# Loading the first experts' weights during the second layer, and routing the last sequence before its shared expert

**Trace summary.** The page is one execution under the profiler, slowest core; times in us unless marked ns, Lnnn a source line. Parts: engine busy times, 40 slices in busy tenths (PEclk is TensorE's granted clock), DMA queues, the critical chain, the costliest instruction groups (busy, mean ns, idle before and its releaser), DMA issues. The chain is left out here.

```text
span 1711.7 us, 25299 instructions
## 1 busy us (share of the span) xinstructions
PE 1353.3 (79%) x8844; PEld 961.7 (56%) x8844; DVE 1051.0 (61%) x2389; ACT 804.9 (47%) x1706; POOL 336.5 (20%) x380
## 2 busy tenths in 40 slices
PE   4889999999998826999943998978979888519910
PEld 3657566666665415888831555655656555318810
DVE  4666776776775422333331677887797888507767
ACT  0455555555556502222200778777777788103300
POOL 0000100101000024555320000320321311326610
PEclk8999999999999967999976769889789888659965
DMA  4000011000100104333201122232232240139777
GB/s 164 5 27 32 24 45 32 19 31 24 45 27 19 45 18 141 121 126 118 76 14 36 27 64 72 74 103 67 79 91 48 77 113 12 32 131 291 235 223 229
DMA packets 140873, 135.05 MB, mean 79 GB/s; under 512 B 58945, under 2 KB 124934, under 8 KB 138569
## 3 DMA queue, kind: packets, MB, share of 16 engines
q1 hardware_dynamic: 125244, 88.46, 17.8%
q0 software_dynamic: 14928, 40.40, 7.0%
q10 hardware_dynamic: 576, 4.58, 0.7%
HBM read 78.89 MB, written 62.96 MB: 83 GB/s over the span
## 5 line engine op out<-in xcount | busy, mean ns | idle before, releaser
L1534 ACT ACTIVATE wide<-wide,negm 124x371 bf16<-124x371 bf16 x384 | 208.1, 632 | 3.4 <-DVE negm L1631 3.4
L758 DVE TENSOR_REDUCE negm<-ps 128x3 f32<-128x1113 f32 x128 | 168.1, 1314 | 53.8 <-PE ps L486 53.6
L644 ACT ACTIVATE pT<-ps 128x384 f32<-128x384 f32 x306 | 139.5, 491 | 124.4 <-PE ps L505 123.7
L1524 ACT CAST wide<-ps 124x372 bf16<-124x372 f32 x384 | 156.6, 492 | 53.8 <-PE ps L1369 52.9
L1631 DVE TENSOR_REDUCE negm<-wide 124x3 f32<-124x1113 bf16 x128 | 166.8, 1303 | 7.1 <-ACT wide L1524 7.0
L503 PE MATMUL ps<-wide 99*128 99x384 bf16 x384 | 127.8, 333 | 12.8 <-ACT pT L644 10.5
L1382 PEld LDWEIGHTS ps<-cb,wide 124*124 124x124 bf16 (+1 forms) x1152 | 88.8, 153 | 53.7 <-issue 29.8
L1382 PE MATMUL ps<-cb,wide 124*124 124x124 bf16 (+1 forms) x1152 | 111.1, 245 | 8.1 <-DVE qr L1642 3.8
L379 POOL DMA_INDIRECT slots<-xg,slotu x96 | 96.0, 1000 | 96.3 <-DVE slotu L1729 68.6
L1640 DVE COPY qr<-ps 124x744 bf16<-124x744 bf16 x128 | 68.8, 537 | 73.2 <-PE ps L1382 73.0
L483 PE MATMUL ps<-wide 96*128 96x371 bf16 x384 | 105.7, 325 | 7.0 <-DVE negm L758 4.9
(11 more groups left out here) (309 smaller groups left out, 2835.0 us busy)
## 6 DMA issues: line engine op xcount, KB each, us to landing
wide<-parts SPq DMA_DIRECT2D x23, 640.0 KB, 5.0
wide<-w_expert SPq DMA_DIRECT2D x32, 384.0 KB, 4.0
slots<-cin SPq DMA_DIRECT2D x8, 1060.0 KB, 5.3
big<-slots SPq DMA_DIRECT2D x32, 265.0 KB, 4.2
parts<-zero SPq DMA_DIRECT2D x32, 256.0 KB
raw<-qkv_flat SPq DMA_DIRECT2D x24, 184.5 KB
halves<-xg SPq DMA_DIRECT2D x8, 512.0 KB
parts<-zero SPq DMA_DIRECT2D x32, 115.0 KB
```

The source lines that it names most:

```text
L644: act.activation(probs0[x % PROBS][:, t, :], ps[:, 3 + c % 2, 0:SP], ACT.Exp, scale=SCALE).then_inc(s_exp, 1)
L758: dve.tensor_reduce(negm[:, :, h], ps[:, 0:3, 0:S], AX, ALU.max, negate=True).then_inc(s_max, 1)
L1524: act.copy(rounded[:, x % 2, j, :], ps[0:HP, SCORED[j], 0:HQ]).then_inc(s_rnd, 1)
L1534: act.activation(probs[:, x % 2, j, 0:S], rounded[:, x % 2, j, 0:S], ACT.Exp, bias=negm[0:HP, j, x % H:x % H + 1], scale=1.0).then_inc(s_e ...
```

**Starting point.**

| What | us |
|---|---|
| Runs: median (lowest to highest of 3) | 1718.45 (1715.9 to 1719.53) |
| The profiled execution, its own time | 1713.49 |
| Its span in the trace | 1711.7 |
| PE busy in the span | 1353.3 (79%) |
| DVE busy | 1051.0 (61%) |
| ACT busy | 804.9 (47%) |
| POOL busy | 336.5 (20%) |

**Reference program.**

```python
h = h + _L1_attn_ref(_layernorm(h, axis=-1), ...)
# _L1_ffn_ref on the normed h:
logits = x @ gate_w.T
probs = jax.nn.softmax(logits, axis=-1)
topk_w, topk_idx = jax.lax.top_k(probs, K)          # K = 4 of E = 32
topk_w = topk_w / jnp.sum(topk_w, axis=-1, keepdims=True)
...
buf = jnp.zeros((E, C + 1, h), x.dtype).at[e_s, slot].set(x[t_s])
gu = jnp.einsum('ech,ehi->eci', buf[:, :C], w_gate_up)
expert_out = jnp.einsum('eci,eih->ech', _silu_and_mul(gu), w_down)
...
shared = _silu_and_mul(x @ shared_w_gate_up) @ shared_w_down
return (routed + shared).reshape(b, s, h)
```

**Modification.** Two things are done. First, the weights of experts 0 to 4 are no longer loaded at the start of the expert block: SP issues one of these loads in each of the steps 0 to 4 of the second layer, behind the `raw` loads and before the zeros, with a semaphore of their own (`s_early`). The places of the experts in `wide` are turned by three (`room`), so that experts 0 to 4 lie in the places 3 to 7. At the start of the expert block SP waits for the dispatch transfers at once, and then issues the row loads with the weights of experts 5, 6 and 7 between them. PE waits for `s_early` before its first instruction of the block. Second, for the last sequence alone, ACT's Exp of the routing stands before its Tanh of the shared expert, and DVE's `choose` before the two instructions that form `sw` and `sT`.

```diff
+EARLY = 5
...
+        we = wide[:, :].bitcast(F32)[:, 0:GROUP * WE_COLS].rearrange("p (i n) -> p i n", i=GROUP)
+
+        def room(e):
+            return we[:, (e + GROUP - EARLY) % GROUP, :]
...
+                    if 0 <= step < EARLY:
+                        sp.dma_start(room(step), w_expert[step, :, :]).then_inc(s_early, 16)
                     if here(step):
                         for k in range(TOPK):
...
+                    if slot == 10 and r == NB - 1:
+                        act.wait_ge(s_pr, NB)
+                        act.activation(pr, pr, ACT.Exp).then_inc(s_re, 1)
                     if slot == 10 and here(r):
                         n = made(r, "sg0")
...
-                    if slot == 11 and here(r):
+                    if slot == 11 and here(r) and r < NB - 1:
                         act.wait_ge(s_pr, r + 1)
                         act.activation(pr, pr, ACT.Exp).then_inc(s_re, 1)
...
+                    if at == 11 and r == NB - 1:
+                        choose(r)
                     if at == 11 and here(r):
                         dve.wait_ge(s_th, r + 1)
...
-                        choose(r)
+                        if r < NB - 1:
+                            choose(r)
...
         def arrived(e):
 
-            return s_in[e % GROUP], 32 * (e // GROUP + 1)
+            return s_in[e % GROUP], 32 * (e // GROUP + 1) - (16 if e % GROUP < EARLY else 0)
...
-                    sp.dma_start(we[:, e % GROUP, :], w_expert[e, :, :]).then_inc(s_in[e % GROUP], 16)
+                    sp.dma_start(room(e), w_expert[e, :, :]).then_inc(s_in[e % GROUP], 16)
...
-                for e in range(GROUP):
-                    load_weights(e)
                 sp.wait_ge(s_disp, NB * 16 * TOPK * NT)
                 for e in range(GROUP):
                     load_rows(e)
+                    if e + EARLY < GROUP:
+                        load_weights(e + EARLY)
...
+                pe.wait_ge(s_early, 16 * EARLY)
                 rows_to_channels(0)
```

More of the change, by code:

```diff
@@ L316, in audio_tower @@
         s_sent0 = ctx.enter_context(nc.semaphore("s_sent0"))
+        s_early = ctx.enter_context(nc.semaphore("s_early"))
         s_disp = ctx.enter_context(nc.semaphore("s_disp"))
@@ L1847, in audio_tower @@
         xr = bigf[:, 0:GROUP * 2 * ROW].rearrange("p (i t n) -> p i t n", i=GROUP, t=2)
-        we = wide[:, :].bitcast(F32)[:, 0:GROUP * WE_COLS].rearrange("p (i n) -> p i n", i=GROUP)
         xrT = rc[:, :, :, :].rearrange("p a t n -> p (a t n)")[:, 0:2 * KC * CAP].rearrange(
@@ L1918, in down @@
                         pe.wait_ge(s_ye, e - 1)
-                    w = we[:, e % GROUP, KC * 2 * I1:WE_COLS]
+                    w = room(e)[:, KC * 2 * I1:WE_COLS]
                     for t in range(2):
@@ L1941, in _ @@
                         pe.wait_ge(s_act, e - 1)
-                    w = we[:, e % GROUP, 0:KC * 2 * I1].rearrange("p (k n) -> p k n", k=KC)
+                    w = room(e)[:, 0:KC * 2 * I1].rearrange("p (k n) -> p k n", k=KC)
                     for o in range(2):
```

**Effect.** Run time stayed within half a per cent, down by 0.43%.

| | before | changed |
|---|---|---|
| Median of 8 runs each, us | 1716.97 | 1711.76 |
| Lowest to highest | 1715.44 to 1720.06 | 1706.24 to 1715.41 |
| Profiled execution, own time | 1713.49 | 1711.83 |
| Its span | 1711.7 | 1709.9 |

The ratio to the kernel before is 0.9957, 95% interval 0.9945 to 0.9969: 7.4 us faster, between 5.3 and 9.4. The two medians of the table lie closer together, 5.2 us. The prediction was 1709.8 us and 8.7 us of gain. Run again later, beside fresh runs of the kernel before, the changed kernel gave 0.9949 (0.9937 to 0.9962), 8.8 us.

A forecast was written before the change was run, and what follows sets the result against it. TensorE idles before the experts, waiting for the routing's dispatch and the first row load. Gains of 1.08 + 7.6 + 0 + 0 = 8.7 us, taken from the median 1718.45, gave 1709.8 us, range 1705 to 1714.5.

The forecast's parts named there:

- The barrier moves with POOL: Barrier before the expert block: SP's first issue was to move one to one with POOL's dispatch, 9.70 us behind it.
- Part 1, the routing: Last sequence's routing: Exp and `choose` run before the Tanh, so `mark` and all behind it come 1.08 us earlier.
- Part 2, the start: Start of expert block: first gate-up product 6.4 us after SP's first issue instead of 13.96, 7.6 us earlier.
- Nothing is handed back: Later expert block: no new TensorE wait for rows or weights takes back the gain; 3.03 us an expert stays.
- The clock: TensorE's clock at the expert block's start: taken as 0, between 0.8 us won and 0.4 us lost.
- Part 3, the five loads: Second layer, steps 0 to 4: the added weight loads cost 0, at most 8.5 us if every one were exposed.
- The cover that I named: Second layer: PE stands 3.21 us in this slot waiting for DVE, so a small delay of ACT costs nothing.
- The sum: Whole kernel: 1.08 + 7.6 + 0 + 0 = 8.7 us gained, from the median 1718.45 to 1709.8 us.
- The late clock: Expert block: TensorE stays at its lower clock eight microseconds more, costing 4 us, 1713.8 us; chance 0.12.
- The handed-back start: Expert block: TensorE waits later for loads of experts 8 on; only 1.1 us stays, 1717.4 us; chance 0.08.
- The slower second layer: Slot 12, steps 0 to 4: loads delay `raw`, the clock stays down; 22.8 us cost, 1732.6 us; chance 0.05.

**Why the prediction was right.**

- **The barrier moves with POOL.** From POOL's last dispatch to SP's first issue it is 9.65 to 9.70 us in all twelve profiles. Right.
- **Part 1, the routing.** Forecast 1.08 us; 1.07 by the traces (13.95 against 15.01 to 15.04); the runs of the routing alone, 0.7 us faster to within 1.9, can't tell this from nothing. Right, and in the manner forecast, `choose` in the wait for the Tanh.
- **Part 2, the start.** Forecast: first gate-up product 6.4 us after SP's first issue; found 6.16, 6.59, 6.48, 6.48 and, with the loads ahead of `raw`, 7.72 in the five profiles with this start, by the timeline, against 13.96, 13.56, 14.30 and 14.07 in the four with the old one. The forecast gain was 7.6, between 7.4 and 8.4; the means differ by 7.3 (13.97 less 6.69), just under the lower end, and by 7.5 without the fifth profile. The second row load was usable after 5.2 to 5.7 us in four of the five, 5.5 forecast, and after 6.8 in the fifth; why it was late there stays open. The rate of 225 GB/s over the first four microseconds is near the 234 of before. The Trainium skill ("DMA: Bandwidth & Descriptors", Anatomy of one DMA) fits a single transfer on GpSimd's path as a fixed 2.0 us and its bytes at 436 GB/s, by which the prediction had its estimate of 4.1 us. SP's three transfers behind one another took 5.2 to 5.7 us, so for them the measurement decides.
- **Nothing is handed back.** Right: TensorE's pace is 3.03 us an expert, and its one wait from 1534 to 1636 us is 1.6 us for DVE, before and after alike. No wait for rows or weights comes back.
- **The clock.** I had taken 0 between 0.8 won and 0.4 lost. Against the one profile before, the changed kernel's first lost 0.36 on the first gate-up product, 0.41 on the transposes behind it and 0.27 on the second product. But the old start is not the same each time either: its first product takes 3.05, 3.60, 2.93 and 3.04 us in four profiles, the new one's 3.41, 3.24, 3.41, 3.41 and 3.21. From the first gate-up product to the first load of the final sum it is 105.84, 105.56, 104.98, 105.57 and 104.95 us with the new start (mean 105.4) and 104.77, 105.52, 104.64 and 104.75 with the old (104.9). So 0.5 us are lost, where the prediction took 0 and allowed 0.4. This term of the sum was mis-sized.
- **Part 3, the five loads.** Forecast 0; measured 0.9 us faster to within 2.2. ACT's waits for `raw` in the layer are 25.8 to 26.5 us with five loads behind `raw` (four profiles) and 25.2 to 27.4 with no load in these steps (seven profiles). Right. The cover that I named, TensorE standing in this slot anyway, was hardly asked for with the loads behind `raw`. With the loads ahead of `raw` ACT waited 6.4 us more, and TensorE's idle time did not grow. That shows that something covers a late `raw`; it does not show that it is this pause of 3.21 us and no other.
- **The sum.** By the traces 1.07 + 7.3 - 0.5 = 7.9 us; by the times 7.4 and 8.8. The predicted 1709.8 lies 2.0 and 0.2 us below the two medians, 1711.76 and 1710.01. It was added to a median of three runs, 1718.45; over eight runs the kernel before has 1716.97, and in the later set 1718.99, so how near the absolute number comes is in part luck of the base.
- **The rivals.** The late clock: the product's 3.41 us is the small form of it, not the 4 us. The handed-back start: not seen. The slower second layer: tried by putting the loads ahead of `raw`, it cost about 2 to 3 us by the times, far from the 22.8. The price was much too high: the pause of TensorE did not grow.

What I did not see is in the base: the profiled execution of before, on which the sum was made, was a lucky one. Its second layer took 582.02 us where seven other profiles of kernels without fillers have 585.1 to 585.6 (with the loads ahead of `raw`, 588.35), and its time lay below all eight runs. Against it the first profile of the changed kernel, with 588.13, was an unlucky one. The 6.1 us between them are no cost of the loads: of the seven profiles three have loads behind `raw` (585.1 to 585.6) and four have none there (585.2 to 585.6).

**What to carry to other kernels.**

A load that the end waits for costs what lies ahead of it in its queue: here, with the eight weight loads taken from in front of them, the first rows came 9.2 us earlier (12.17 to 2.96), of which 7.3 reached the first gate-up product, since it needs the second rows too; taking the one load from between the first rows and the second gave 1.1 more. Look for a stretch in which neither the DMA engines nor the destination are in use, and put such loads there; from just ahead of the last dispatch to the barrier there was room for all eight, which is simpler than spreading five over a layer and gained 11.0 us where the five had 7.4 to 8.8, a difference that the intervals do not part. When two single profiles disagree with the runs, split both at the same landmarks and compare each stretch with a third and a fourth profile before a cause is named.

**What the runs showed of the hardware.**

- In most sets of runs the time of one kernel goes with the mean granted clock of TensorE from execution to execution (26 runs of the kernel before: correlation -0.86, 8 us between the fastest and the slowest; 17 and 15 others: -0.54 and -0.10). Two profiles that did the same 2943 products in the second layer spent 483.4 and 493.1 us on them, at a clock of 0.84 and 0.82, and differ by 6 us in 585.
- In step 1 of the kernel before TensorE paused for 3.21 us, the granted clock fell to 0.50 and stayed there for 13 us while TensorE was busy nearly throughout; stretches at 0.50 in the steps 1 to 6 last up to 23 us. With products of zeros and constants in the pauses the clock fell all the same, for 5 to 6 us in four of these steps and for 16 to 17 in two.
- Row loads behind each other on an idle queue: the first was usable 3.0 us after its issue, and the next, with 664 thousand bytes ahead, 5.2 to 5.7 us after the first issue, once 6.8. With 271 thousand ahead it was 4.1.
- From POOL's last indirect transfer ahead of the barrier to SP's first issue behind it, it took 9.65 to 9.70 us in twelve profiles, and 9.20 to 9.21 at the barrier before.
